# The low product of h on POOL in tiles 0 to 4, and the down weights laid out by DMA transposes

## The chip, the cores and the metric

The kernel runs on the 8 cores of one Trainium2 chip. Each core takes 2 of the 16 sequences and no core talks to another. The time is the device time of the slowest core in microseconds (us), and the time of a kernel is the median over its runs.

## What is computed

```python
def reference(x, ctx, w_gate, w_up, w_down):      # x (16,512,256), ctx (16,64,256)
    x = x + softmax(layernorm(x) @ ctx.T) @ ctx   # per sequence
    z = layernorm(x)
    gate, y = fp4_linear(z, w_gate), fp4_linear(z, w_up)     # 256 -> 704
    h = silu(gate) * y
    return x + fp4_linear(h, w_down)                         # 704 -> 256

def fp4_linear(x, w):       # both operands rounded in blocks of 16 along the contracted dim
    scale = max(max|block| / 6, 1e-12)
    q = nearest of {0,.5,1,1.5,2,3,4,6} to |block / scale|, with the sign, times scale
    return einsum('bsk,nk->bsn', q(x), q(w))
```

## The kernel before

**Tiles and stages.** A core has 1024 rows: 4 pairs q of 2 tiles of 128 rows, so 8 tiles n. For each pair there is attention (`score`, `exps`, `transpose_probs`, `mix`, `add_attention`), then the second layer norm (`squares`, `rstd`, `norm_shift`, `normalise`), then z is rounded to the grid (`z_*`), transposed and multiplied with the gate and up weights (`gate_and_up(n, k)`, three PSUM banks k). The weights are rounded the same way in six pieces, `w_*(0..3)` for gate and up and `w_*(4)`, `w_*(5)` for down.

**A rounded number in two parts.** The rounded integer grid (fp16) is multiplied by a scale kept as a high part (bf16) and a low part (fp16). So z, h and the weights each exist as a high and a low product, and the matmuls add high by high, high by low and low by high.

**One tile of h.** `gate_times_up(n)` (POOL L442 for tiles 1 to 6, DVE L1032 for 0 and 7) makes h (128x704). DVE finds block maxima and scales (`h_block_max` L1037, `h_block_scale`, `h_inverse`), POOL divides (`h_over_scale` L434), ACT takes the magnitude (`h_magnitude` L668), DVE rounds (`h_round_up` L1084, `h_round_back` L1092, which gives `h_grid`). POOL makes the two parts of the scale (`scale_times_exponent` L456, `h_scale_high` L463, `h_scale_low` L471; for tile 7 DVE makes them), and DVE makes both products `h_times_scale(n, 0)` (high) and `h_times_scale(n, 1)` (low), line L1100, which write `h_hl`. PE transposes `h_hl` (`transpose_h(n, part)`, L1473: part 0 is 5 chunks of the high product, part 1 the remaining 6, chunk 5 of which straddles high and low), ACT copies them to `hT` (`save_hT` L675), and PE runs `down(n)`: 17 matmuls of 256 columns (L1492, L1495). Its result is scaled by `h_out` (`out_factor` L447 on POOL) and added to the rows, by ACT `save_down` L681 and POOL `add_down` L452 for tiles 0 to 4, by DVE `add_down` L1108 for 5 to 7. Two tiles share each buffer (`n % 2`).

**The down weights.** `w_times_scale(4, .)` and `w_times_scale(5, .)` (DVE L945) write `dn_hi` and `dn_lo`; `wrap_down` (L951) repeats the first 64 columns of `dn_hi` behind its end. `transpose_dn(0..4)` on PE (L1424, L1428) transposes 34 blocks of 128x128 into PSUM through the two banks that `transpose_h` uses later, and `save_dn(0..4)` on ACT (L634) copies them to `wd`, which `down` reads.

**What sets the order.** Each engine has its own list of operations, written out by hand, and runs it strictly in that order; semaphores make an operation wait for what it reads and for buffers to come free. SP's queue issues the loads and, at the end, five stores, each after the rows are ready. `fill_idle(c)` on PE (L1332) is c matmuls of 512 columns on a tile of zeros that nobody reads; `fill_behind_z(q, c)` is the same after a wait for `zT` of pair q. Both write `down_ps`.

## Time and profile before

| | us |
|---|---|
| median of 2 runs | 99.67 (99.59 to 99.75) |
| the profiled execution, time | 100.14 |
| the profiled execution, span of its slowest core (core 0) | 98.4 |
| spans of the eight cores | 98.4, 96.9, 97.3, 97.1, 98.0, 97.6, 96.9, 98.3 |
| busy on core 0: PE, DVE, ACT, POOL | 89.0, 85.2, 74.7, 65.1 |

The rows are of core 0 where no core is named. PE is TensorE, PEld its weight loads, DVE VectorE, ACT ScalarE, POOL GpSimd, SPq the queue of SyncE. L442 is line 442 of the kernel.

### The profile page before, as it was taken

How to read it: one execution, taken by the hardware profiler on the slowest of the kernel's cores; microseconds unless marked ns; L12 is line 12 of the kernel's file. 1: busy time of each engine (PE TensorE's matmuls, PEld its weight loads, DVE VectorE, ACT ScalarE, POOL GpSimd, SP SyncE). 2: the span in 40 equal slices, each digit the busy share in tenths (PEclk: the TensorE clock that was granted, in tenths of full speed). 3: DMA queues.
4: the chain of work that ended last, by engine and by line, in shares of the span. 5: the costliest groups of instructions: out<-in, count | busy, mean ns of one | idle time of the engine just before them, and what ended most of it. 6: DMA issues, size and time to landing. Idle time of an engine off the chain costs nothing.

```text
span 98.4 us, 2003 instructions; the slowest of 8 cores (96.9 to 98.4 us)
## 1 busy us (share of the span) xinstructions
PE 89.0 (90%) x620; PEld 53.9 (55%) x620; DVE 85.2 (87%) x220; ACT 74.7 (76%) x165; POOL 65.1 (66%) x89
## 2 busy tenths in 40 slices
PE   5998399979988969999699999999999999999990
PEld 1352344745746645555455653566556667788860
DVE  1593889499999999999999999999999999999621
ACT  5025633999999899989999989998579486876530
POOL 6205263279360510887499999999999999994900
PEclk9999958999999999999999999999999999999998
DMA  2979999300000000000000000000000000002062
GB/s 45 240 215 267 297 284 351 140 4 0 3 0 7 0 0 0 0 7 0 0 0 0 0 3 3 0 7 0 0 0 0 10 0 0 0 0 107 7 248 72
DMA packets 2970, 5.69 MB, mean 58 GB/s; under 512 B 336, under 2 KB 720, under 8 KB 2960
## 3 DMA queue, kind: packets, MB, share of 16 engines
q1 hardware_dynamic: 2960, 5.57, 18.7%
q8 instruction: 5, 0.08, 0.4%
q14 instruction: 5, 0.04, 0.1%
HBM read 4.52 MB, written 1.05 MB: 57 GB/s over the span
## 4 chain that ended last, share of the span: by engine, by line
PE 53%; DVE 19%; ACT 9%; DMA 9%; issue 5%; SPq 2%; POOL 1%; DVEq 0%
PE gu_ps L1462 22%; DMA xT_in<-xT_dram 9%; PE down_ps L1492 7%; PE hT_ps L1473 5%; PE gu_ps L1492 4%; PE down_ps L1495 4%; PE down_ps L1332 4%; ACT wgu L625 2%; PE gu_ps L1495 2%; DVE gu_hl L945 2%; PE hT_ps L1424 1%; ACT L648 1%; DVE z L1011 1%; DVE z_grid L1016 1%; SPq L342 1%
## 5 line engine op out<-in xcount | busy, mean ns | idle before, releaser
L1462 PE MATMUL gu_ps<-wgu,zT 128*128 128x512 f16 (+1 forms) x144 | 30.2, 361 | 0.0
L1332 PE MATMUL down_ps<-idle_load 128*128 128x512 f16 x68 | 20.2, 445 | 1.2 <-DVE idle_load L1111 1.2
L1462 PEld LDWEIGHTS gu_ps<-wgu,zT 128*128 128x128 f16 x144 | 13.6, 98 | 13.5 <-issue 0.5
L675 ACT ACTIVATE hT<-hT_ps 128x640 f16<-128x640 f16 (+1 forms) x16 | 11.4, 756 | 4.1 <-PE hT_ps L1473 4.1
L421 POOL TENSOR_TENSOR w_v<-w_v,w_inv 128x704 f32<-128x704 f32 (+3 forms) x5 | 8.8, 1761 | 8.2 <-DVE w_inv L867 8.2
L406 POOL TENSOR_TENSOR ln_rstd<-ln_vareps,minus_half 128x2 f32<-128x2 f32 x8 | 7.1, 883 | 10.7 <-DVE ln_vareps L834 10.4
L434 POOL TENSOR_TENSOR h<-h,h_inv 128x704 f32<-128x704 f32 x8 | 12.8, 1596 | 0.2 <-DVE h_inv L1046 0.2
L1332 PEld LDWEIGHTS down_ps<-idle_load 128*128 128x128 f16 x68 | 7.3, 113 | 9.8 <-issue 4.8
L442 POOL TENSOR_TENSOR h<-up,silu 128x704 f32<-128x704 f32 x6 | 10.3, 1712 | 1.4 <-ACT up L658 1.4
L1492 PE MATMUL down_ps<-wd,hT 128*128 128x256 f16 x55 | 10.4, 274 | 0.0
L648 ACT ACTIVATE silu<-gu_ps,gu_exp 128x256 f32<-128x256 f32 (+1 forms) x16 | 8.7, 557 | 0.8 <-PE gu_ps L1462 0.7
L848 DVE TENSOR_REDUCE w_scale<-w_v 128x32 f32<-128x512 f32 (+3 forms) x6 | 5.4, 909 | 4.0 <-DMA w_v<-w_gu_dram 4.0
L668 ACT ACTIVATE mag_ps<-h 128x704 f32<-128x704 f32 x8 | 6.1, 764 | 2.3 <-POOL h L434 2.2
L1037 DVE TENSOR_REDUCE h_max<-h 128x44 f32<-128x704 f32 x8 | 7.7, 966 | 0.1
L1092 DVE SCALAR_TENSOR_TENSOR h_grid<-mag_ps,h 128x704 f16<-128x704 f32 x8 | 7.1, 889 | 0.1
L1495 PE MATMUL down_ps<-wd,hT 128*128 128x256 f16 (+1 forms) x30 | 7.1, 274 | 0.0
L1084 DVE SCALAR_TENSOR_TENSOR h<-mag_ps,h 128x704 f32<-128x704 f32 x8 | 7.0, 870 | 0.0
L1473 PE MATMUL hT_ps<-ident,h_hl 128*128 128x128 f16 x88 | 6.7, 219 | 0.0
L658 ACT ACTIVATE up<-gu_ps,gu_exp 128x256 f32<-128x256 f32 (+1 forms) x12 | 6.7, 555 | 0.0
L1473 PEld LDWEIGHTS hT_ps<-ident,h_hl 128*128 128x128 f16 x88 | 5.8, 98 | 1.2 <-DVE h_hl L1100 0.4
L1492 PE MATMUL gu_ps<-wd,hT 128*128 128x256 f16 x33 | 6.3, 274 | 0.0
L1355 PE MATMUL mag_ps<-ctxT_c,xT_in 128*128 128x64 f32 x32 | 4.4, 280 | 2.0 <-DMA xT_in<-xT_dram 2.0
(134 smaller groups left out, 205.0 us busy)
## 6 DMA issues: line engine op xcount, KB each, us to landing
x_in<-x_dram SPq DMA_DIRECT2D x4, 256.0 KB, 9.9
xT_in<-xT_dram SPq DMA_DIRECT2D x4, 256.0 KB, 10.1
out_dram<-x SPq DMA_DIRECT2D x3, 256.0 KB, 2.3
w_v<-w_dn_dram SPq DMA_DIRECT2D x2, 352.0 KB, 10.1
w_v<-w_gu_dram SPq DMA_DIRECT2D x2, 256.0 KB, 3.2
w_v<-w_gu_dram SPq DMA_DIRECT2D x1, 512.0 KB, 7.4
w_v<-w_gu_dram SPq DMA_DIRECT2D x1, 384.0 KB, 8.9
out_dram<-x SPq DMA_DIRECT2D x2, 128.0 KB, 1.9
```

The lines of the kernel that those rows point to most:

```text
L406: pool.tensor_tensor(ln_rstd[i][:], ln_vareps[i][:], minus_half[:], ALU.pow).then_inc(ln_rstd_ready[which], 1)
L421: pool.tensor_tensor(v, v, over_pairs(w_inv[:, own(k)], c), ALU.mult).then_inc(w_v_ready[k], 1)
L434: pool.tensor_tensor(v, v, over_h_blocks(h_inv[:, n]), ALU.mult).then_inc(h_v_ready[n], 1)
L442: pool.tensor_tensor(h[n % 2][:], up[n % 2][:], silu[n % 2][:], ALU.mult).then_inc(h_ready[n], 1)
L648: act.activation(by_chunk(silu[n % 2][:])[:, c, :], gate_view()[:, c, :], ACT.Silu, scale=gu_exp[:, 0:1]).then_inc(silu_ready[part], 1)
L675: act.activation(hT[n % 2][:, chunks[0]:chunks[-1] + 1, :].rearrange("p c n -> p (c n)"), hT_bank(part)[:, 0:len(chunks) * P], ACT.Copy).t ...
L1037: dve.tensor_reduce(h_max[:, n, :, 0:HB // ODD], h_blocks(h[n % 2][:]).rearrange("p j (a b) t -> p a b j t", a=ODD), AX_XY, ALU.max, apply ...
L1332: pe.matmul(down_ps[:], idle_load[:, 0:P], idle_load[:], start=True, stop=True)
L1462: last = pe.matmul(gu_ps[:, a * P:b * P], zT[q][:, t, zh, c, :], wgu[:, wh, c, a * P:b * P], start=(i == 0), stop=(i == len(steps) - 1))
L1473: last = pe.transpose(hT_bank(part)[:, m * P:(m + 1) * P], h_hl[n % 2][:].rearrange("p h f -> p (h f)")[:, ch * P:(ch + 1) * P], ident16[:])
L1492: last = pe.matmul(down_view(n), hT[n % 2][:, ch, :], wd[:, ch, :], start=(ch == 0), stop=(ch == HC - 1))
L1495: pe.matmul(down_view(n), hT[n % 2][0:rows, ch, :], wd[0:rows, HC + ch, :], start=False, stop=False)
```

## The change

1. POOL gets an `h_times_scale`, used for the low product of tiles 0 to 4 (`LOW_ON_POOL`); DVE keeps all high products and the low ones of tiles 5 to 7.
2. `transpose_dn` and `save_dn` go. SP issues six DMA transposes after its loads, once `dn_hi` is wrapped, both low products of the down weights are there and the end of `dn_lo` is zeroed. `down(0)` waits for them.
3. The lists of all four engines are put in another order. In front of and among the PE work the numbers of fill matmuls change: 62 `fill_idle` and 6 `fill_behind_z` become 75 and 12.

```diff
-        dn_lo = sb("dn_lo", [P, KC, F], F16)
+        dn_lo = sb("dn_lo", [P, KC, F + HALF], F16)
+        LOW_ON_POOL = (0, 1, 2, 3, 4)
 # SP, behind the loads
+            def transpose_dn(c):
+                hi = dn_hi[:, c, :]
+                lo = dn_lo[:, c, :]
+                at = slice(c * P, (c + 1) * P)
+                sp.dma_start_transpose(out=wd[:, 0:LC, at], in_=hi[:, 0:LC * P]).then_inc(wd_loaded, 16)
+                sp.dma_start_transpose(out=wd[:, LC:HC, at], in_=hi[:, LC * P - F:HC * P - F]).then_inc(wd_loaded, 16)
+                sp.dma_start_transpose(out=wd[:, HC:HC + LC, at], in_=lo[:, 0:LC * P]).then_inc(wd_loaded, 16)
+            sp.wait_ge(dn_padded, 1)
+            sp.wait_ge(dn_wrapped, 1)
+            sp.wait_ge(w_lo_ready, PIECES)
+            transpose_dn(0)
+            transpose_dn(1)
 # POOL
+            pool.memset(dn_lo[:, :, F:F + HALF], 0.0).then_inc(dn_padded, 1)
+            def h_times_scale(n, hl):
+                pool.wait_ge(h_grid_ready, n + 1)
+                pool.wait_ge(h_scale_lo_ready, n + 1)
+                if n >= 1 and n - 1 not in LOW_ON_POOL:
+                    pool.wait_ge(h_lo_ready, n)
+                if n >= 2:
+                    pool.wait_ge(hT_ready, 2 * (n - 1))
+                pool.tensor_tensor(rows_of_pairs(h_hl[n % 2][:, hl, :], 1), rows_of_pairs(h_grid[n % 2][:], 1),
+                                   over_pairs(h_scale_lo[:, n], 1), ALU.mult).then_inc(h_lo_ready, 1)
 # PE
@@ def transpose_h
-                    pe.wait_ge(wT_saved, GU_B + DN_B)
+                    pe.wait_ge(wT_saved, GU_B)
@@ def down
                 if n == 0:
                     pe.wait_ge(zT_saved, PAIRS)
+                    pe.wait_ge(wd_loaded, 16 * 3 * KC)
```

POOL's list behind `add_attention(3, .)`, before and after (gtu is `gate_times_up`, hos `h_over_scale`, zos `z_over_scale`, zsh and zsl `z_scale_high` and `z_scale_low`, ste `scale_times_exponent`, hsh and hsl `h_scale_high` and `h_scale_low`, of `out_factor`, add `add_down`, half `half_of_down_exponent`, LOW the new product):

```text
before: rstd(1,2) rstd(1,3) gtu1 hos0 zos2 zsh2 hos1 ste0 hsh0 zsl2 hsl0 gtu2 zos3 zsh3 half of0 hos2 zsl3
        hsh1 of1 ste1 gtu3 hsl1 gtu4 hos3 ste2 hsh2 hsl2 hos4 ste3 hsh3 gtu5 hsl3 gtu6 hos5 hsh4 of2 of3
        hos6 hsh5 ste4 hsl4 ste5 hsl5 add0 ste6 hsh6 hos7 of4 of5 add1 hsl6 add4 add3 of6 of7 add2
after:  rstd(1,2) hsh0 of0 ste0 rstd(1,3) gtu1 hsl0 hos0 zos2 zsh2 hos1 zsh3 zsl2 hsh1 gtu2 zsl3 zos3 LOW0
        hos2 gtu3 ste1 hsl1 LOW1 hsh2 ste2 gtu4 hsl2 ste3 hos3 hsh3 LOW2 hsl3 of1 hos4 gtu5 LOW3 gtu6 hos5
        hsh4 of2 of3 ste4 hos6 hsl4 hsh5 LOW4 ste5 hsl5 hos7 hsh6 of4 add1 ste6 hsl6 of5 add0 add2 add3 of6
        add4 of7
```

In the new list `half_of_down_exponent` stands ahead of `z_scale_high(1)`. PE's list, cut:

```diff
-            fill_idle(10)
+            fill_idle(28)
             center_ctx()
-            fill_idle(12)
+            fill_idle(4)
             score(0)
-            fill_idle(9)
+            fill_idle(10)
             transpose_probs(0)
...
             gate_and_up(0, 2)
+            spread_exponents(1)
             mix(3)
-            spread_exponents(1)
-            fill_behind_z(0, 6)
             gate_and_up(1, 0)
             gate_and_up(1, 1)
             gate_and_up(1, 2)
+            fill_behind_z(0, 5)
             transpose_z(1)
-            transpose_dn(0)
-            transpose_dn(1)
             gate_and_up(2, 0)
             gate_and_up(2, 1)
+            fill_behind_z(1, 2)
             gate_and_up(2, 2)
+            fill_behind_z(1, 1)
             gate_and_up(3, 0)
-            transpose_dn(2)
-            transpose_dn(3)
             gate_and_up(3, 1)
+            gate_and_up(3, 2)
+            fill_behind_z(1, 2)
             transpose_z(2)
-            transpose_dn(4)
-            gate_and_up(3, 2)
+            fill_behind_z(2, 2)
             gate_and_up(4, 0)
...
             gate_and_up(5, 2)
+            transpose_h(1, 1)
             down(0)
```

On DVE the low product of piece 5 of the weights, `w_times_scale(5, 1)`, moves from ahead of `z_block_max(2)` to behind `z_times_scale(2, 1)`; the five low products of h go; the rest of the list changes places by a few operations. In the tail DVE runs, in both kernels, `h_times_scale(5,1)`, `h_times_scale(6,0)`, `h_round_up(7)`, `h_scale_high(7)`, `h_round_back(7)`, `h_times_scale(6,1)`, `h_times_scale(7,0)`, and later `h_times_scale(7,1)`.

## Rows read from the trace of the kernel before

**Rows 1.** The page, busy time in the span, and GB/s in 40 slices
```profile
PE 89.0 (90%) x620; PEld 53.9 (55%) x620; DVE 85.2 (87%) x220; ACT 74.7 (76%) x165; POOL 65.1 (66%) x89
GB/s 45 240 215 267 297 284 351 140 4 0 3 0 7 0 0 0 0 7 0 0 0 0 0 3 3 0 7 0 0 0 0 10 0 0 0 0 107 7 248 72
```
**Rows 2.** One window of core 0: PE, PEld, DVE, ACT, POOL busy; clock
```profile
72.00:80.00 8.00, 8.00 (x63) 4.97 (x62) 7.88 (x18) 5.64 (x11) 8.00 (x10) 1.00 0.01 3
```
**Rows 3.** The chain that ended last: start us, us, what; first and last PE-bound steps
```profile
48.61 1.07 PE hT_ps L1424 x16
...
95.76 0.48 DVE x L1108
```
**Rows 4.** The cores: span and mean granted TensorE clock
```profile
core 0: 98.4 us, clock 0.979
core 1: 96.9 us, clock 1.000
...
core 5: 97.6 us, clock 1.000
```
**Rows 5.** Timeline of PE, core 0: start us, us, what, idle before it
```profile
11.46 1.22 PE L1355 MATMUL mag_ps<-ctxT_c,xT_in 128*128 128x64 f32 x8 [2.03 <-DMA xT_in<-xT_dram]
12.47 3.72 PE L1332 MATMUL down_ps<-idle_load 128*128 128x512 f16 x9
```
**Rows 6.** Timeline of PE, core 3, the same nine fills
```profile
11.84 2.10 PE L1332 MATMUL down_ps<-idle_load 128*128 128x512 f16 x9
```
**Rows 7.** Timeline of DVE, core 0
```profile
18.64 0.17 DVE L834 TENSOR_SCALAR ln_vareps<-rows_squares 128x2 f32<-128x2 f32 x1 [1.35 <-ACT z_mag L696]
```
**Rows 8.** Groups by line: xcount, busy us, mean ns
```profile
L634 ACT ACTIVATE wd<-hT_ps 128x1024 f16<-128x1024 f16 (+1 forms) x5 | 4.3, 895 | 0.0
L1424 PE MATMUL hT_ps<-ident,dn_hi 128*128 128x128 f16 x22 | 1.6, 220 | 0.4 <-DVE dn_hi L951 0.4
L1428 PE MATMUL hT_ps<-ident,dn_lo 128*128 128x128 f16 (+1 forms) x12 | 1.0, 221 | 0.0
```
**Rows 9.** The tile h_hl: ns min/median/max, first and last start
```profile
L1100 DVE TENSOR_TENSOR h_hl<-h_grid,h_scale_lo x8: 512/568/827, 58.0 to 91.7; 128x704 f16<-128x704 f16 x8
```
**Rows 10.** Groups of POOL by form: operations on 704 columns
```profile
L434 POOL TENSOR_TENSOR h<-h,h_inv 128x704 f32<-128x704 f32 x8 | 12.8, 1596 | 0.2 <-DVE h_inv L1046 0.2
...
L421 POOL TENSOR_TENSOR w_v<-w_v,w_inv 128x704 f32<-128x704 f32 x2 | 3.4, 1683 | 2.3 <-DVE w_inv L867 2.3
```
**Rows 11.** Timeline of POOL, core 0
```profile
48.49 1.69 POOL L442 TENSOR_TENSOR h<-up,silu 128x704 f32<-128x704 f32 x1 [1.41 <-ACT up L658]
...
54.40 0.27 POOL L456 TENSOR_TENSOR h_scaled<-h_scale,h_expinv 128x44 f32<-128x44 f32 x1
...
75.65 1.68 POOL L442 TENSOR_TENSOR h<-up,silu 128x704 f32<-128x704 f32 x1
77.29 1.81 POOL L434 TENSOR_TENSOR h<-h,h_inv 128x704 f32<-128x704 f32 x1
...
84.56 0.65 POOL L463 TENSOR_TENSOR h_scale_hi<-h_scale,h_expinv 128x88 bf16<-128x88 f32 x1
85.44 1.53 POOL L434 TENSOR_TENSOR h<-h,h_inv 128x704 f32<-128x704 f32 x1 [0.23 <-DVE h_inv L1046]
```
**Rows 12.** Timeline of DVE, the low product of tile 3
```profile
77.02 0.69 DVE L1100 TENSOR_TENSOR h_hl<-h_grid,h_scale_lo 128x704 f16<-128x704 f16 x1
```
**Rows 13.** Timelines of core 0: six fills, a product of z, the start of down(0)
```profile
42.09 1.47 PE L1332 MATMUL down_ps<-idle_load 128*128 128x512 f16 x6
...
56.33 0.57 DVE L1023 TENSOR_TENSOR z_hl<-z_grid,z_scale_lo 128x512 f16<-128x512 f16 x1
...
67.19 0.27 PE L1492 MATMUL down_ps<-wd,hT 128*128 128x256 f16 x1
```
**Rows 14.** The page, DMA issues: KB each, median us to landing
```profile
w_v<-w_dn_dram SPq DMA_DIRECT2D x2, 352.0 KB, 10.1
...
out_dram<-x SPq DMA_DIRECT2D x2, 128.0 KB, 1.9
```

More of the change, by code:

```diff
@@ L507, in _ @@
             rstd(0, 1)
+            w_over_scale(3)
             w_over_scale(4)
-            w_over_scale(3)
             rstd(1, 0)
@@ L521, in _ @@
             rstd(1, 2)
+            h_scale_high(0)
+            out_factor(0)
+            scale_times_exponent(0)
             rstd(1, 3)
             gate_times_up(1)
+            h_scale_low(0)
             h_over_scale(0)
@@ L527, in _ @@
             h_over_scale(1)
-            scale_times_exponent(0)
-            h_scale_high(0)
+            z_scale_high(3)
             z_scale_low(2)
-            h_scale_low(0)
+            h_scale_high(1)
             gate_times_up(2)
+            z_scale_low(3)
             z_over_scale(3)
-            z_scale_high(3)
-            half_of_down_exponent()
-            out_factor(0)
+            h_times_scale(0, 1)
             h_over_scale(2)
-            z_scale_low(3)
-            h_scale_high(1)
-            out_factor(1)
-            scale_times_exponent(1)
-            gate_times_up(3)
-            h_scale_low(1)
-            gate_times_up(4)
-            h_over_scale(3)
-            scale_times_exponent(2)
-            h_scale_high(2)
-            h_scale_low(2)
+            gate_times_up(3)
+            scale_times_exponent(1)
+            h_scale_low(1)
+            h_times_scale(1, 1)
+            h_scale_high(2)
+            scale_times_exponent(2)
+            gate_times_up(4)
+            h_scale_low(2)
+            scale_times_exponent(3)
+            h_over_scale(3)
+            h_scale_high(3)
+            h_times_scale(2, 1)
+            h_scale_low(3)
+            out_factor(1)
             h_over_scale(4)
-            scale_times_exponent(3)
-            h_scale_high(3)
             gate_times_up(5)
-            h_scale_low(3)
+            h_times_scale(3, 1)
             gate_times_up(6)
@@ L558, in _ @@
             out_factor(3)
+            scale_times_exponent(4)
             h_over_scale(6)
+            h_scale_low(4)
             h_scale_high(5)
-            scale_times_exponent(4)
-            h_scale_low(4)
+            h_times_scale(4, 1)
             scale_times_exponent(5)
             h_scale_low(5)
-            add_down(0)
-            scale_times_exponent(6)
-            h_scale_high(6)
-            h_over_scale(7)
-            out_factor(4)
-            out_factor(5)
-            add_down(1)
-            h_scale_low(6)
-            add_down(4)
+            h_over_scale(7)
+            h_scale_high(6)
+            out_factor(4)
+            add_down(1)
+            scale_times_exponent(6)
+            h_scale_low(6)
+            out_factor(5)
+            add_down(0)
+            add_down(2)
             add_down(3)
             out_factor(6)
+            add_down(4)
             out_factor(7)
-            add_down(2)
         @block.scalar
@@ L743, in _ @@
             save_gu(3)
+            normalise(1, 0)
+            save_zT(0)
             save_probsT(3)
[L745 to L746 removed]
             normalise(1, 1)
@@ L1238, in _ @@
             h_round_back(0)
+            wrap_down()
             z_round_up(2)
             z_round_back(2)
+            z_inverse(3)
+            h_round_up(1)
             z_times_scale(2, 0)
             z_times_scale(2, 1)
-            h_row_top(1)
-            z_inverse(3)
-            h_round_up(1)
-            h_exponent(0)
-            h_times_scale(0, 1)
+            w_times_scale(5, 1)
             h_block_max(2)
@@ L1251, in _ @@
             h_times_scale(0, 0)
-            h_exponent(1)
             h_round_back(1)
             h_row_top(2)
-            h_exponent_inverse(1)
+            z_round_up(3)
             h_exponent_inverse(2)
-            h_exponent(2)
-            z_round_up(3)
+            h_round_up(2)
             z_round_back(3)
+            h_times_scale(1, 0)
             z_times_scale(3, 0)
-            z_times_scale(3, 1)
-            h_round_up(2)
             h_round_back(2)
@@ L1496, in down @@
                 last.then_inc(down_ready, 1)
+            fill_idle(28)
+            center_ctx()
+            fill_idle(4)
+            score(0)
             fill_idle(10)
-            center_ctx()
-            fill_idle(12)
-            score(0)
-            fill_idle(9)
             transpose_probs(0)
@@ L1573, in _ @@
             transpose_h(3, 0)
+            transpose_h(3, 1)
             down(2)
-            transpose_h(3, 1)
             transpose_h(4, 0)
```

302 lines of the change are left out of this document (138 added, 164 removed).

## The prediction

> **What bounds the kernel now.** I read the page's busy times first [rows 1]: PE 90%, DVE 87%, POOL only 66% of the span. By them POOL looks free to take work. The windows say otherwise: in 8 us of the second half [rows 2] PE and POOL are busy 8.00 us and DVE 7.88, while ACT has 2.4 us to spare; the windows on both sides, from 48 to 88 us, look alike. POOL's 66% is an average over a nearly idle first half and a full second one. The chain that ended last [rows 3] runs on PE alone from 48.61 to the last addition at 95.76, so PE sets the end, but with DVE and POOL level with it. In the first half the chain goes through DVE and ACT. There one thing stands out in the view of the cores [rows 4]: core 0 has clock 0.979 and a span of 98.4, as cores 4 and 7 are below 1 (98.0 and 98.3), and the five others, at 1.000, lie between 96.9 and 97.6. The timeline shows why: PE idles 2.03 us for `xT`, and then nine fills take 3.72 us on core 0 [rows 5] against 2.10 on core 3 [rows 6]; that is the step from 2.4 to 1.2 GHz. `transpose_probs(0)` stands behind them, and DVE idles 1.35 us a little later [rows 7].
>
> All durations are of the profiled execution, whose time was 100.14 with a span of 98.4. The median of the runs is 99.67, 0.47 below it. I work out a shift and put it on 99.67.
>
> **The front.** 28 fills ahead of `center_ctx` and 4 behind it, for 10 and 12, leave PE busy until `xT` is there: ten at the slow start end near 5.6, eighteen more at 2.10/9 = 0.23 us [rows 6] near 9.8, then the centring (1 us) and four fills (0.9), 11.7, against the 11.46 at which `score(0)` began [rows 5]. So the clock should not fall on any core. Worth: from core 0 to the slowest of the undisturbed cores 98.4 - 97.6 = 0.8 us, to their middle (97.1) 1.3 [rows 4]. I take 1.0. If the clock falls anyway it is 0; the extra fills cost nothing there, since PE waits for the same DMA.
>
> **Down weights off PE and ACT.** ACT loses five copies, 4.3 us [rows 8], but ACT is the engine with time to spare, so nothing by itself. PE loses 34 transposes, 1.6 + 1.0 = 2.6 us [rows 8], and gets six more fills behind z (12 for 6) at 1.47/6 = 0.245 us [rows 13], 1.5 us. `gate_and_up(1)` no longer stands behind six fills (1.47), but it still waits for `gate_times_up(0)`, and `mix(3)` now stands behind `spread_exponents(1)`; I count 0.8 us of earlier start for it and for `up(1)`, between 0 and 1.47. Later `gate_and_up(3, 2)` is no longer there to bridge the copy of zT(2), and PE meets other copies of ACT too early: I estimate 2.9 us of new waiting, between 0 and 3. `transpose_h(1, .)`, 0.6 us, has come ahead of `down(0)`. So `down(0)`, now at 67.19 [rows 13], starts at 67.19 - 1.0 - 0.8 - 2.6 + 1.5 + 0.6 + 2.9 = 67.8. What is left behind it lasts as before less the moved transposes: 95.76 - 67.19 - 0.6 = 28.0 [rows 3, 13]. PE alone would end near 95.8, no sooner than now.
>
> **Low product on POOL.** DVE loses five operations of at least 0.51 us (median 0.57) [rows 9], about 3 us. It is not what ends last then. POOL gets five. No row has this operation on POOL. The nearest is `w_over_scale` with the same access pattern on 704 columns of f32, 1.68 us; `h_over_scale` takes 1.60 on as many [rows 10]. Its operands are 2-byte here: half the bytes would make it 0.85 if bytes set the price. The bounds are 0.5 (what DVE needs [rows 9]) and 1.8 (`h_over_scale` with a collision [rows 11]). The two rows agree within 5% for different patterns, so the count of elements seems to set the price, and I take 1.65: 5 x 1.65 = 8.25 us more.
>
> POOL's full stretch runs from `gate_times_up(1)` at 48.49 to the end of `h_over_scale(7)`, 85.44 + 1.53 = 86.97 [rows 11]: 38.5 us with 0.4 idle. Out of it go seven small operations, moved ahead of its start or behind its end: `scale_times_exponent`(0) and (6), `h_scale_high`(0) and (6), `half`, `out_factor(0)`, `add_down(0)`; the first starts at 54.40 and the last at 84.56 [rows 11], and they take 3.75 together. Ports: the low product of DVE at 77.02 begins inside POOL's operation of 75.65, takes 0.69 instead of 0.51, and POOL's next one takes 1.81 instead of 1.53 [rows 9, 11, 12]. So an operation of DVE that meets one of POOL costs both: 0.28 us on POOL. Three of the five that leave were lengthened so: 0.9 less (0 to 1.4). The stretch becomes 38.5 + 8.25 - 3.75 - 0.9 = 42.1. It starts 1.0 (front) + 0.8 earlier, 46.7, and ends at 88.8, 1.8 later than now. With 0.5 for the product it ends 3.9 sooner than now, with 1.8 and no relief 3.5 later.
>
> The Trainium skill (SBUF — State Buffer, "Who interferes with whom") says that a DVE instruction with two SBUF inputs and a GpSimd instruction that reads SBUF exclude each other, whoever issues first. By that rule each product on POOL also holds up DVE's high products, and the relief of 0.9 may be given back: the stretch would end at 89.7. By its opposite, no exclusion at all, there would be neither relief nor loss. The trace agrees with the rule at 77 us.
>
> **The tail.** `h_over_scale(7)` is followed, as now, by magnitude, rounding, two products, transposes and `down(6)`, `down(7)`: 95.76 - 86.97 = 8.8 us. New is that `h_scale_high(6)` stands behind it on POOL, and DVE's `h_times_scale(6, 0)`, which needs it, ahead of `h_round_up(7)`: short operations, mostly hidden under ACT's magnitude. I add 0.1. Shift +1.9: **101.6 us**.
>
> **The DMA transposes.** SP waits for `w_times_scale(5, 1)`, now behind `z_times_scale(2, 1)`, which began at 56.33 [rows 13] and took 0.57; with one product more (0.5) and the front gain, 56.4. Behind SP's wait stand only the stores, wanted 30 us later. The six transposes move 2 x 2176 columns of 128 x 2 bytes, 1.11 MB. No row shows one. Low bound: the highest rate of a slice, 351 GB/s [rows 1], and one store's 1.9 us [rows 14]: 3.2 + 1.9 = 5.1. High bound: three times 352 KB, one behind another at the 10.1 us of the loaded queue [rows 14], 30. I take 8, nearer the unloaded rows, as the queue is empty then: there at 64.4, needed at 67.8. Hidden, with 3 us to spare, and since POOL holds the end back, 5.
>
> The Trainium skill (VectorE: DVE Perf Modes, "The three transpose paths") gives 1309 ns for a 128x128 block by DMA; one after another 34 blocks would take an estimated 44.5 us and `down(0)` could not start before 101, an end near 129. The same skill (Advanced Engine Details and Errata, "X-Bar Transpose (TRN2)") calls transposes as fast as regular DMAs, an estimated 3 us for 1.11 MB at 350 GB/s. No run so far shows which.
>
> **Rivals and chances.** The forecast, POOL as the bound, +1.9: 0.42.
>
> PE sets the end as now, the product on POOL costs near 0.9 or its collisions less: PE's new waits are 2 us of the 2.9, and the end comes 0.9 sooner: 98.8. For it: PE heads the chain now. Against: POOL has no idle time to give. 0.24.
>
> Faster: DVE is the engine that paces the tiles now (7.88 of 8.00), it loses 3 us, PE 1.1 net, POOL's price is low and PE's new waits don't come. PE then ends 2.9 sooner, 96.8. 0.14.
>
> Transposes late, a transfer that becomes the bound: it decides from 97.7 - 28.0 = 69.7 at `down(0)`, that is 13.3 us for the six. With 17 us it starts at 73.4 and ends 28.0 later, 101.4 for 95.8: 105.3. 0.17. Within it, 0.03 for blocks served one after another, at three times 10.1 us or more an end above 115.
>
> That the change doesn't do what it says: POOL's products finish but DVE must wait for them as `h_round_back(n + 2)` waits for `h_lo(n)`, so that DVE only trades work for waiting. It gives the forecast's time, since POOL already sets it; 0.03, counted with it.
>
> The measurement tells about 2% from no change, 97.7 to 101.7. The forecast's own range, 100.4 to 103, lies on both sides of it, half each; so faster 0.14, same 0.46, slower 0.40. The range that holds 8 of 10 runs from 97.3 to 104.3.
>
> **What would show it.** Right: nine fills or ten at 0.23 us on every core and all clocks at 1.000; the POOL product at 1.5 to 1.8 us; POOL without idle time from 46.7 to 88.8 and DVE with several us of idle time ended by POOL; the chain through POOL and then the tail; last transpose landed before 67. Wrong: a product under 1 us, PE gaps at `down(0)` ended by a DMA, a chain still wholly on PE, or a start of `gate_times_up(1)` later than 47.5.

## The result, and the profile after

| | before | changed |
|---|---|---|
| median of the runs beside each other | 99.89 us (10 runs) | 108.94 us (11 runs) |
| ratio | | 1.087, 95% interval 1.081 to 1.093 |
| profiled execution, its span | 100.14, 98.4 (core 0) | 108.55, 106.7 (core 5) |
| `gate_times_up(1)` starts on POOL | 48.49 | 52.00 |
| from there to the end of `h_over_scale(7)` (POOL's stretch) | 38.48 | 43.15 |
| from there to the end of the span | 11.43 | 11.55 |

The change makes the kernel 8.7% slower; 1.9 us were forecast, it is 9. Some executions are slower, whatever the kernel, with a lower clock on one die or both: medians include them (as the profiled executions of b2, c2 and c5), ratios leave them out, and "none" stands in the table of the experiments where too few others were left.

The last three lines of the table split the slowest core's span: 8.3 us more are +3.5 in front of the stretch (forecast -1.8), +4.7 in it (forecast +3.6) and +0.1 behind it (forecast +0.1).

The page of the changed kernel: busy time, and the granted clock in 40 slices of 2.7 us; against [rows 1] no engine is busy for a larger share of the span than before.
```profile
PE 93.7 (88%) x605; PEld 55.7 (52%) x605; DVE 87.9 (82%) x215; ACT 71.7 (67%) x160; POOL 69.4 (65%) x95
PEclk9999999985557999999999999999999999999999
```
The cores, against [rows 4]: six of eight lost the clock, where in the kernel before three had.
```profile
core 0: 104.1 us, clock 0.967
core 1: 104.3 us, clock 1.000
...
core 5: 106.7 us, clock 0.952
core 6: 104.2 us, clock 0.967
core 7: 102.4 us, clock 1.000
```
**The front.** PE's timeline of core 5: start, duration, what, idle time before it.
```profile
1.18 8.54 PE L1346 MATMUL down_ps<-idle_load 128*128 128x512 f16 x28 [1.18 <-DVE idle_load L1130]
...
11.56 1.10 PE L1369 MATMUL mag_ps<-ctxT_c,xT_in 128*128 128x64 f32 x8
12.50 2.32 PE L1346 MATMUL down_ps<-idle_load 128*128 128x512 f16 x10
...
22.28 0.38 PE L1379 MATMUL mag_ps<-ident,probs 128*64 128x128 f32 x2 [1.82 <-issue]
...
25.31 1.81 PE L1369 MATMUL mag_ps<-ctxT_c,xT_in 128*128 128x64 f32 x8
27.05 2.07 PE L1390 MATMUL mag_ps<-ctx_rows,probsT 64*128 64x256 f32 x4
29.05 4.59 PE L1346 MATMUL down_ps<-idle_load 128*128 128x512 f16 x11
```
The old dip is gone as forecast: `score(0)` has no wait at 11.56, and the ten fills behind it go at 0.23 us each [rows 5, 6]. But PE idles 1.82 us for `probs` ahead of 22.28, and then the clock falls to 1.2 GHz. Core 7 has the same idle time and keeps 2.4 GHz; what the clock costs is the difference in its rows:
```profile
24.12 1.13 PE L1390 MATMUL mag_ps<-ctx_rows,probsT 64*128 64x256 f32 x4
25.18 2.55 PE L1346 MATMUL down_ps<-idle_load 128*128 128x512 f16 x11
```
The clock costs 2.0 us on the eleven fills, and 0.9 on `mix(1)` in front of them.

Why `probs(1)` is late stands in the timelines of DVE, POOL and ACT on core 5:
```profile
19.20 0.29 DVE L972 TENSOR_REDUCE s_max<-mag_ps 128x2 f32<-128x128 f32 x1
19.41 1.78 DVE L884 TENSOR_SCALAR w_inv<-w_recip 128x88 f32<-128x88 f32 x1
21.11 0.15 DVE L977 SCALAR_TENSOR_TENSOR s_bias<-s_max,ln_rstd 128x2 f32<-128x2 f32 x1
```
```profile
19.32 3.62 POOL L437 TENSOR_TENSOR w_v<-w_v,w_inv 128x768 f32<-128x768 f32 x2
```
```profile
21.29 0.41 ACT L625 ACTIVATE probs<-mag_ps,s_bias,ln_rstd 128x64 f32<-128x64 f32 x1 [2.14 <-DVE s_bias L977]
```
`w_inverse(4)`, an operation on 88 columns that takes 0.19 us elsewhere, takes 1.78. It starts 0.09 us behind the start of POOL's `w_over_scale(3)` and lasts until that ends (two operations of some 1.8 us stand in the row). The new lists run `w_inverse(3)` early and `w_over_scale(3)` ahead of `(4)`, so POOL starts just before `score_bias(1)` and what stands in front of it. On core 1 it meets `score_bias(1)` itself:
```profile
18.97 3.47 POOL L437 TENSOR_TENSOR w_v<-w_v,w_inv 128x768 f32<-128x768 f32 x2
...
19.12 1.70 DVE L977 SCALAR_TENSOR_TENSOR s_bias<-s_max,ln_rstd 128x2 f32<-128x2 f32 x1
```
Two columns take 1.70 us. On four cores it is this operation (1.69 to 1.73 us), on the other four `w_inv` (1.77 to 1.84); in the kernel before `s_bias` takes at most 0.16 us on any core, and `w_inv` 0.22 on core 0. The Trainium skill (SBUF — State Buffer, "Who interferes with whom") calls the port pair that the two engines share an exclusive lock, and says that the order of issue decides who blocks, not the shape of the operation. By that rule the price is what is left of POOL's operation, whatever the size of DVE's, and these rows agree: 1.70 us for two columns and 1.78 for 88.

**The stretch.** PE's waits on core 5 between `gate_times_up(1)` and `down(0)`, which now starts at 75.01:
```profile
53.76 2.76 PE L1459 MATMUL gu_ps<-wgu,zT 128*128 128x512 f16 x12 [1.62 <-ACT zT L660]
...
62.55 0.61 PE L1437 MATMUL down_ps<-ident,z_hl 128*128 128x128 f16 x8 [0.41 <-issue]
...
64.27 0.61 PE L1346 MATMUL down_ps<-idle_load 128*128 128x512 f16 x2 [1.12 <-ACT zT L660]
...
70.38 0.45 PE L1470 MATMUL hT_ps<-ident,h_hl 128*128 128x128 f16 x5 [1.08 <-DVE h_hl L1119]
```
They add up to 4.2 us; the forecast allowed 0 to 3. Two windows of core 5 (columns as in [rows 2]) show who is full when: from 56 to 64 us DVE and POOL, from 72 to 80 PE and POOL.
```profile
56.00:64.00 8.00, 6.75 (x40) 3.24 (x38) 7.93 (x14) 4.85 (x9) 8.00 (x10) 1.00 0.00 0
72.00:80.00 8.00, 8.00 (x62) 5.00 (x61) 6.55 (x16) 5.73 (x11) 8.00 (x12) 1.00 0.13 25
```
POOL's groups (busy, mean ns | idle) and its two ends, against [rows 10, 11]. The product costs 1.57 us (1.65 forecast); the gate's product has gone from a mean of 1.71 us to 1.95 and `h_over_scale` from 1.60 to 1.54.
```profile
L450 POOL TENSOR_TENSOR h<-h,h_inv 128x704 f32<-128x704 f32 x8 | 12.3, 1540 | 0.5 <-DVE h_inv L1063 0.5
L458 POOL TENSOR_TENSOR h<-up,silu 128x704 f32<-128x704 f32 x6 | 11.7, 1947 | 0.6 <-ACT up L680 0.6
...
L467 POOL TENSOR_TENSOR h_hl<-h_grid,h_scale_lo 128x704 f16<-128x704 f16 x5 | 7.9, 1572 | 0.1
```
```profile
52.00 1.88 POOL L458 TENSOR_TENSOR h<-up,silu 128x704 f32<-128x704 f32 x1
...
93.63 1.52 POOL L450 TENSOR_TENSOR h<-h,h_inv 128x704 f32<-128x704 f32 x1 [0.21 <-DVE h_inv L1063]
```
**The transposes.** The tile `dn_lo`: SP's time for an issue, and the page's median from issue to landing.
```profile
L381 SPq DMA_TRANSPOSE wd<-dn_lo x2: 1257/1389/1521, 66.6 to 70.7; - x2
...
DMA to landing us min/median/max: 2.8/3.1/3.3
```
Each holds SP some 1.3 us and lands 3 us after its issue; six take about 10 us from 63.95 on.

### The profile page after: what moved, and what is told of

Same layout as the page of the kernel before. It is cut to its first block, busy times and chain, and to the rows that moved or that the text cites. A ratio compares the mean times of both kernels' runs of the same rounds, so it can differ in the third digit from the quotient of the medians.

```text
span 106.7 us, 1976 instructions; the slowest of 8 cores (102.4 to 106.7 us)
## 1 busy us (share of the span) xinstructions
PE 93.7 (88%) x605; PEld 55.7 (52%) x605; DVE 87.9 (82%) x215; ACT 71.7 (67%) x160; POOL 69.4 (65%) x95
## 4 chain that ended last, share of the span: by engine, by line
PE 51%; ACT 15%; DMA 10%; issue 8%; DVE 6%; SPq 5%; POOL 3%; ACTq 0%; POOLq 0%; DVEq 0%
PE gu_ps L1459 17%; DMA ctx_rows<-ctx_dram 10%; PE down_ps L1346 9%; PE down_ps L1490 5%; PE gu_ps L1490 4%; ACT wgu L656 4%; PE hT_ps L1470 3%; PE mag_ps L1390 3%; PE down_ps L1493 3%; ACT silu L670 2%; POOL h L450 2%; PE mag_ps L1369 2%; SPq L343 2%; PE gu_ps L1493 2%; ACT z L619 2%
## 5 line engine op out<-in xcount | busy, mean ns | idle before, releaser
L1459 PE MATMUL gu_ps<-wgu,zT 128*128 128x512 f16 (+1 forms) x144 | 30.9, 361 | 2.4 <-ACT zT L660 1.9
L1346 PE MATMUL down_ps<-idle_load 128*128 128x512 f16 x87 | 27.0, 451 | 2.3 <-DVE idle_load L1130 1.2
L1346 PEld LDWEIGHTS down_ps<-idle_load 128*128 128x128 f16 x87 | 9.3, 113 | 14.5 <-issue 7.4
L450 POOL TENSOR_TENSOR h<-h,h_inv 128x704 f32<-128x704 f32 x8 | 12.3, 1540 | 0.5 <-DVE h_inv L1063 0.5
L458 POOL TENSOR_TENSOR h<-up,silu 128x704 f32<-128x704 f32 x6 | 11.7, 1947 | 0.6 <-ACT up L680 0.6
L445 POOL TENSOR_TENSOR z<-z,z_inv 128x512 f32<-128x512 f32 x3 | 3.6, 1216 | 8.6 <-DVE z_inv L1003 8.6
L467 POOL TENSOR_TENSOR h_hl<-h_grid,h_scale_lo 128x704 f16<-128x704 f16 x5 | 7.9, 1572 | 0.1
```

The source lines that it names most:

```text
L450: pool.tensor_tensor(v, v, over_h_blocks(h_inv[:, n]), ALU.mult).then_inc(h_v_ready[n], 1)
L458: pool.tensor_tensor(h[n % 2][:], up[n % 2][:], silu[n % 2][:], ALU.mult).then_inc(h_ready[n], 1)
L467: pool.tensor_tensor(rows_of_pairs(h_hl[n % 2][:, hl, :], 1), rows_of_pairs(h_grid[n % 2][:], 1), over_pairs(h_scale_lo[:, n], 1), ALU.mul ...
L1346: pe.matmul(down_ps[:], idle_load[:, 0:P], idle_load[:], start=True, stop=True)
L1459: last = pe.matmul(gu_ps[:, a * P:b * P], zT[q][:, t, zh, c, :], wgu[:, wh, c, a * P:b * P], start=(i == 0), stop=(i == len(steps) - 1))
```

## The experiments

Times are medians beside the runs of before on the same chip. "Stretch" is, as above, from the start of `gate_times_up(1)` to the end of `h_over_scale(7)` on POOL, which leaves the front out; "start" is that of `gate_times_up(1)`. Both are given over the eight cores of the profiled execution. Where the ratio is none, the text rests on the start and the stretch.

| run | time, us | ratio to before | start | stretch |
|---|---|---|---|---|
| a1_old_front | 106.6 | 1.063 (1.056-1.069) | 46.7-48.5 | 43.3-44.9 |
| a2_new_front | 103.6 | none | 49.8-51.8 | 38.4 |
| a3_bridge | 106.3 | 1.060 (1.057-1.064) | 47.2-48.2 | 43.4-45.0 |
| a4_low_on_dve | 113.8 | 1.137 (1.133-1.141) | 48.1-51.2 | 48.4-48.8 |
| b1_product_alone | 109.1 (106.1-109.9) | none | 46.7-48.8 | 44.7 |
| b2_dma_alone | 99.9 | 0.999 (0.994-1.005) | 47.0-51.4 | 38.4 |
| b3_first_dip_gone | 99.3 | 0.985 (0.975-0.995) | 46.4-47.3 | 38.4 |
| b4_dma_and_dip_gone | 99.9 | 0.992 (0.987-0.998) | 46.9-48.7 | 38.4 |
| c1_short_product | 106.1 | 1.057 (1.049-1.065) | 47.2-48.5 | 43.7-44.1 |
| c2_wrap_early | 108.7 | none | 47.8-48.9 | 45.4-46.4 |
| c4_small_ops_moved | 100.6 | 1.005 (1.001-1.009) | 46.7-48.1 | 38.3 |
| c5_small_ops_and_dma | 101.0 | 1.005 (1.001-1.009) | 47.1-52.5 | 38.3 |
| e1_both_old_order | 107.2 | 1.069 (1.055-1.082) | 46.7-49.3 | 44.7 |
| e2_gate_up_bridges_zT | 106.1 | 1.062 (1.054-1.069) | 47.3-48.2 | 43.4-44.5 |
| e3_bridge_and_short_product | 105.9 | 1.057 (1.047-1.067) | 47.3-47.8 | 43.7-45.4 |
| e4_no_fills_behind_z | 107.1 | 1.070 (1.064-1.076) | 47.2-49.8 | 43.5-45.2 |
| f1_dve_lighter_short_product | 104.4 | 1.050 (1.038-1.062) | 47.4-48.2 | 42.7 |
| f2_dve_lighter_full_product | 105.1 | 1.057 (1.045-1.070) | 47.1-48.5 | 42.7-44.0 |

### The front: the order, and the clock

**a1_old_front** is the changed kernel with the old lists up to these entries, and **a2_new_front** the kernel before with the new ones up to there:
```
gate_and_up(0, 2)  silu_of_gate(0, 1)  gate_times_up(0)  rstd(1, 1)
```


> The kernel after, with the lists of all four engines in the order of before up to the first tile of gate and up (on PE up to gate_and_up(0, 2)); everything behind that as after. Theory: the profiled times split into a start of gate_times_up(1) that is 3.5 us later on the slowest core (52.0 for 48.5), a stretch of POOL that is 4.7 us longer (43.15 for 38.48), and the rest. If the new order of the first part causes the first, gate_times_up(1) starts near 48 here, no core shows its clock at 1.2 GHz between 20 and 30 us, and the time is near 104.5 to 105.5, halfway down. Rival: the late start comes from what stands behind the cut (the list around mix(3) and half_of_down_exponent), then it starts at 50 or later and the time stays near 107 to 109.

> The reverse: the kernel before, with only the first part of the lists in the order of after (products of h on DVE, transposes on PE). Theory: the first part alone makes it slower, by 2 to 4 us, to 102 to 104, with six or so cores at 1.2 GHz from about 20 us on, and POOL's stretch stays at 38.5. Rival: the first part is harmless by itself, then it stays at 99 to 100.5.

The new front alone costs the kernel before 3.3 us (103.58 for 100.25; its four runs lie between 102.4 and 104.5) with a stretch unchanged at 38.4; the old front gives the changed kernel 2.3 back. All eight cores of a2_new_front have clocks of 0.949 to 0.966, and on all of them PE idles 1.7 to 2.1 us ahead of `transpose_probs(1)`. In a1_old_front it idles there 0.7 us at most, and neither `s_bias` nor `w_inv` exceeds 0.22 us.

**a3_bridge** covers that idle time:
```diff
             score(1)
-            fill_idle(6)
+            fill_idle(14)
             transpose_probs(1)
```


> The kernel after with fill_idle(14) for fill_idle(6) ahead of transpose_probs(1), eight matmuls on zeros more, in the 1.8 us in which PE stands idle at about 20 us. Theory: the idle time lets the clock fall to 1.2 GHz, which costs the slowest core about 3 us; with the gap filled the clock stays at 2.4 GHz on every core and the time falls by 2.5 to 3.5 us, to 105.5 to 106.5; gate_times_up(1) then starts at 47.5 to 48.5 everywhere. Rival: the clock is only a passenger, the late start comes from scores and maxima that come late in DVE's list; then the clocks are at 1 and the time stays within 1 us of 108.9.

Clocks are 0.996 or more on all cores, the start is at 47.2 to 48.2, and the kernel gains 2.7 us. Eight matmuls of no use pay 2.7 us: that part is the price of the clock. That the idle time comes from POOL's `w_over_scale(3)` was read in the rows above, and not tried by itself.

**b3_first_dip_gone** does in the kernel before only what the change does about its first dip:
```diff
-            fill_idle(10)
+            fill_idle(28)
             center_ctx()
-            fill_idle(12)
+            fill_idle(4)
             score(0)
-            fill_idle(9)
+            fill_idle(10)
```


> The kernel before with the fills of the first stage of the changed one alone: 28 ahead of center_ctx, 4 ahead of score(0), 10 behind it, in place of 10, 12 and 9. The forecast took 1.0 us for the dip of the clock at 12 to 16 us. Theory: gate_times_up(1) starts 0.8 to 1.3 us earlier than in the run of before on the same core (46.2 to 47.5), time 98.7 to 99.3. Rival (PE was not what the front waited for, or the dip only moves to a later idle stretch): same start within 0.4, time 99.5 to 100.5, or a new stretch at 1.2 GHz behind 20 us.

All clocks 0.999 or more, the start 0.7 us earlier on the middle core, the time 1.5% down (0.5 to 2.5%). This part of the forecast, 1.0 us, was right, and this kernel has the lowest ratio of all.

### The two parts, each alone in the old order

**b1_product_alone**, with the wait that orders DVE's low product of tile 5 behind POOL's:
```diff
-            h_times_scale(n, 1)       # DVE, n = 0 to 4
             h_scale_low(n)            # POOL; tile 0: out_factor(0)
+            h_times_scale(n, 1)       # POOL
```


> The kernel before with one part of the change alone: POOL multiplies the rounded h by the low part of its scale in tiles 0 to 4, each placed behind h_scale_low of its tile (tile 0 behind out_factor(0)); front, transposes on PE and the order of everything else stay as before. Theory (POOL works nearly without a pause from gate_times_up(1) to h_over_scale(7), so each product counts there): the stretch of 38.4 us grows by 5 x 1.6 = 8 us less the waits that the products fill, at most 3.75 us by the profile of before: 42.7 to 46.4, the time 104 to 108, gate_times_up(1) starting where it did (47 to 48.5). Rival (the growth of the stretch in the changed kernel came from its new waits and the transposes, the products lie in POOL's waits): stretch under 41, time under 103.

The stretch is 44.7 on all eight cores, 6.2 more. POOL's time in it, from each start to the next without the idle time, adds up from the timelines: products +7.4, `h_scale_high` and `scale_times_exponent` -1.8, `h_scale_low` +0.7, all others and idle time -0.1. So where POOL has no idle time each product counts, and the small operations, which now meet DVE less, give back about 1 (that the meetings are the cause is read from their lengths alone). DVE has time then (core 5):
```profile
72.00:80.00 8.00, 5.84 (x41) 3.28 (x39) 5.26 (x12) 4.94 (x10) 7.68 (x10) 1.00 0.00 0
```
**b2_dma_alone** has the transposes alone, **b4_dma_and_dip_gone** with the fills of b3_first_dip_gone.
```diff
-            transpose_dn(i)           # PE, i = 0 to 4
-            save_dn(i)                # ACT
+            transpose_dn(c)           # SP, DMA, c = 0, 1
```


> The kernel before with the other part alone: the down weights are laid out by six DMA transposes on SP's queue, transpose_dn and save_dn gone, nothing put in their place. Theory (they lie beside POOL's stretch, which sets the end): stretch 38.4 within 0.5, time 99.5 to 100.5, down(0) later than before but not what sets the end. Rival 1 (the transposes' landing holds down(0) and with it hT's banks, h_hl and DVE): stretch 40 or more, time 102 or more. Rival 2 (ACT and PE freed of 4.3 and 2.6 us feed POOL earlier): stretch 37.5 or less, time 99 or less. Rival 3 (the gaps that the transposes leave on PE let its clock fall): granted clock 0.97 or less on most cores, fills and gate_and_up at twice their length there.

> The kernel before with both: DMA transposes for the down weights, and the fills 28, 4 and 10. If both theories hold (the transposes cost nothing, the dip 1 us): 98.7 to 99.5, faster than both kernels by 0.5 to 1.2 us. If the fills don't move the start of gate_times_up(1): as the DMA transposes alone.

0.999 (0.994 to 1.005): the transposes cost nothing where they start in time (the first of `dn_lo` is issued at 54.2 us on core 5, for 66.6 in the changed kernel), and taking 2.6 us off PE and 4.3 off ACT gives nothing either: PE waits 1.12 us for the copy of zT(1) on core 0 where it had transposed. The stretch is the same. With the fills they are no better than the fills alone.

**e1_both_old_order** is b1 and b2 together.

> Both parts of the change in the order of the kernel before: the product on POOL in tiles 0 to 4 as in b1_product_alone, and the DMA transposes as in b2_dma_alone. Theory (the product costs POOL 6.2 us of its stretch, the transposes nothing): gate_times_up(1) as before, stretch 44.7, time 106 to 107, as b1_product_alone within 0.5 on its clean cores, and as a3_bridge. Rival (PE and ACT freed of the transposes soften it): stretch 43.5 or less.

Stretch 44.7 again on every core: the content of the change, without its order, is the product's 6.2 us and nothing else. What the new order buys stays open: e1 stands at 1.069 and a3_bridge, the new order with the clock up, at 1.060, and their intervals overlap.

### What holds the new order

**a4_low_on_dve** puts the low products back on DVE in the new order:
```diff
-        LOW_ON_POOL = (0, 1, 2, 3, 4)
+        LOW_ON_POOL = ()
             h_times_scale(n, 0)       # DVE, n = 0 to 4
+            h_times_scale(n, 1)
```


> The kernel after with the five low products back on DVE, each right behind the high product of its tile. Theory: they make POOL's stretch from gate_times_up(1) to the end of h_over_scale(7) 4.7 us longer; without them it is 36 to 37.5 us for 43.15 and the time falls by 4 to 6 us, to 103 to 105. Rival: the stretch is paced by PE's list with its fills and waits for zT, or by DVE; then POOL only idles instead, the stretch stays above 41 and the time above 107.

My theory fell: 113.8, not 103 to 105. POOL is idle and waits 6.4 us for `h_inv`; two of the low products last as long as POOL's operations beside them:
```profile
64.89 1.84 DVE L1114 TENSOR_TENSOR h_hl<-h_grid,h_scale_lo 128x704 f16<-128x704 f16 x1
...
80.58 2.00 DVE L1114 TENSOR_TENSOR h_hl<-h_grid,h_scale_lo 128x704 f16<-128x704 f16 x1
```
The run mixes the product's share with where I put it, ahead of DVE's other work, and with new dips of the clock. So the next one leaves the product where it is.

**c1_short_product** is a3_bridge with the product cut to 88 of 704 columns (the low part of seven eighths of h is zero in tiles 0 to 4); `low`, `grid` and `scale` stand for its three operands:
```diff
-                pool.tensor_tensor(low, grid, scale, ALU.mult)
+                at = slice(0, 1)
+                pool.tensor_tensor(low[:, :, at, :], grid[:, :, at, :], scale[:, :, at, :], ALU.mult)
```


> The changed kernel with 14 fills for 6 ahead of transpose_probs(1) (as in a3_bridge, so that the clock stays up), and POOL's low product cut to 88 of its 704 columns in tiles 0 to 4 (the other columns of that half of h_hl are zeros written once at the start; so the low part is left out of seven eighths of h there). It measures what the product's 7.75 us are worth in the new order. Theory (POOL sets the pace from gate_times_up(1) on): the stretch falls from 43.2-44.7 us by most of 5 x 1.2 = 6 us, until something else waits: 38 to 40 us, time 100 to 102. Rival (PE, ACT and DVE in the new order are late as well, with waits for zT, h_hl and down's copies): stretch 41.5 or more, time over 103, POOL's idle time in the stretch up from 2.8 us to 6 or more.

The rival was right. The product falls from 7.75 to 1.88 us, and POOL's idle time in the stretch rises to 7.9; the stretch stays at 43.8 on average for 44.1. On core 0:
```profile
80.41 1.67 POOL L460 TENSOR_TENSOR h<-up,silu 128x704 f32<-128x704 f32 x1 [3.99 <-ACT up L682]
...
89.45 1.52 POOL L452 TENSOR_TENSOR h<-h,h_inv 128x704 f32<-128x704 f32 x1 [1.76 <-DVE h_inv L1065]
```
Where PE stands tells the place. From the start of `gate_times_up(1)` to that of `down(0)`, and from there to the last addition of the chain, over the eight cores:

| | to `down(0)` | from there to the last addition |
|---|---|---|
| before | 18.7 | 28.5-28.6 |
| b1_product_alone (old order) | 19.8 | 34.1 |
| changed | 23.0 on five cores, 24.5 on three | 29.0-29.2 |
| c1_short_product | 23.6-23.9 | 29.0 |
| f1_dve_lighter_short_product | 22.6 | 29.0 |

The old order with the product loses 5.5 us behind `down(0)`, where POOL sets the pace. The new order loses 4.3 to 5.8 us ahead of it, with the product whole or short, and behind it lasts 29.0 either way, PE busy nearly throughout.

The three late cores of the changed kernel have other reasons: two more meetings and one late transfer. On cores 1 and 3 `z_times_scale(3, 1)`, which `transpose_z(3)` waits for, takes 1.94 us for 0.42 on the six others (core 1):
```profile
68.83 1.67 POOL L458 TENSOR_TENSOR h<-up,silu 128x704 f32<-128x704 f32 x1
...
68.84 1.94 DVE L1040 TENSOR_TENSOR z_hl<-z_grid,z_scale_lo 128x512 f16<-128x512 f16 x1
```
On core 2 PE waits 1.30 us at `down(0)`, where a transpose took up to 5.3 us to land. In c1 the same product takes 1.07 to 1.10 us on all eight cores, since the short product has moved POOL ahead; so this may hide some 0.7 us of what c1 saves (the difference to 0.42, an estimate), but not the 6 us of the product.

**c2_wrap_early** starts the transposes 7 us earlier in a3_bridge:
```diff
             w_times_scale(5, 0)
+            w_times_scale(5, 1)
+            wrap_down()
...
-            wrap_down()
...
-            w_times_scale(5, 1)
```


> The changed kernel with the 14 fills of a3_bridge, and DVE's w_times_scale(5, 1) and wrap_down() moved ahead, right behind w_times_scale(5, 0), so that SP starts the DMA transposes some 7 us earlier. Theory (where the clock stays up, down(0) waits for the transposes 0.2 to 1.75 us, PE is late by that, and gate_times_up(6) waits for its up): down(0) without a wait on all cores, POOL's idle time in the stretch 1.1 in place of 2.6 to 3.1 us, stretch 43.2 on all cores, time 1.0 to 1.5 us below a3_bridge (106.3): 104.8 to 105.3. Rival (the two operations delay z and h on DVE by 0.7 us and that goes into the stretch, or transposes earlier only collide elsewhere): time 106 or more.

On core 1 `down(0)` waits for nothing, and the kernel is slower by 2.4 us (108.7 for 106.3, its runs from 107.9 to 110.0): DVE's `w_times_scale(5, 1)` now meets POOL's `gate_times_up(1)`.
```profile
48.30 1.99 DVE L962 TENSOR_TENSOR dn_lo<-w_grid,w_scale_lo 128x704 f16<-128x704 f16 x1
```
1.99 us for 0.51, ahead of `h_inverse(0)`, and the stretch is 1.6 us longer on average. Whatever the earlier transposes gain is less than this meeting costs.

**e2_gate_up_bridges_zT** takes PE's wait for the copy of zT(2) out of a3_bridge, **e3_bridge_and_short_product** out of c1_short_product, and **e4_no_fills_behind_z** leaves out all twelve fills behind z.
```diff
             gate_and_up(3, 1)
-            gate_and_up(3, 2)
-            fill_behind_z(1, 2)
             transpose_z(2)
-            fill_behind_z(2, 2)
+            gate_and_up(3, 2)
```


> The changed kernel with the 14 fills of a3_bridge, gate_and_up(3, 2) put back behind transpose_z(2) as in the kernel before, and the four fills around them (fill_behind_z(1, 2) and (2, 2)) left out. Theory 1 (PE's waits set the new order's pace, the product is hidden): PE loses the wait of 1.1 us for zT(2) and 0.9 us of fills, stretch 42.5 to 43.5 for 44.6, time 104.3 to 105.3 for 106.3. Theory 2 (POOL's products set it while they are whole): stretch 44.2 or more, time within 0.4 of a3_bridge. Theory 3 (DVE sets it): the wait only moves to h_hl, same time.

> c1_short_product (POOL's product on 88 of 704 columns, the rest of that half zeros) with the edit of e2_gate_up_bridges_zT. If PE's wait was what stood behind the product as a second bound: stretch 41 to 42.5 for 43.7, time 103.8 to 105 for 106.1. If DVE is the second bound: as c1_short_product within 0.4.

> The changed kernel with the 14 fills of a3_bridge and none of the 12 fills behind z. If PE's work sets the pace: the fills cost 12 x 0.22 = 2.6 us of it, at most 1.5 in the stretch, time 104.8 to 105.8. If PE only waits in their place: gate_times_up(1) at the same time, stretch 44 to 45, time as a3_bridge (106.3), or slower by a clock that falls in the second half (granted clock 0.97 or less, gate_and_up at twice its length there).

All three give nothing outside the scatter between cores (e2 0.3 us of stretch on average). e4's granted clocks are 0.968 to 0.984 on all cores, for 0.996 or more in a3_bridge, and it is 0.8 us slower: the fills behind z hold the clock. In e2 the wait moves one step ahead, to the transposes of `z_hl` (core 1), where 0.42 had been; DVE's second product of z(2) ends there at 57.85:
```profile
57.95 0.61 PE L1437 MATMUL down_ps<-ident,z_hl 128*128 128x128 f16 x8 [1.81 <-issue]
```
The row names no releaser, but PE starts 0.1 us behind that end here as in a3_bridge: it waits for DVE, whatever is put in between.

**f1_dve_lighter_short_product** and **f2_dve_lighter_full_product** are e3 and e2 with three products of DVE on an eighth of their columns (the rest of those low parts is cleared once at the start):
```diff
+  at = slice(0, 1 if k == PIECES - 1 and hl else HALVES)   # w_times_scale(5, 1)
+  at = slice(0, 1 if q >= 2 and hl else HALVES)            # z_times_scale(2, 1), (3, 1)
```


> e3_bridge_and_short_product, and three products of DVE cut to an eighth of their columns: w_times_scale(5, 1), z_times_scale(2, 1) and z_times_scale(3, 1) (the rest of those low parts is zeros). They took 1.47, 0.52 and 0.42 to 0.9 us there; some 2.2 us less work on DVE, 1.7 of it ahead of 66 us. If DVE sets the pace of the new order once POOL has slack: stretch 41.7 to 42.7 for 43.74, time 104 to 105 for 105.85. If it is neither DVE nor POOL (PE's sum of work and its wait for h_hl): stretch 43.4 or more.

> e2_gate_up_bridges_zT (POOL's product whole) with the same three cuts of DVE. If DVE alone sets the new order's pace: stretch 1 us or more below the 43.4 to 44.5 of e2_gate_up_bridges_zT. If POOL with its whole product is the other wall, close behind: under 0.5 us less, POOL's idle time in the stretch down to 1 us or less, 43.0 to 43.5 on all cores.

With the product short the stretch is 42.7 on all eight cores, 1.0 less than 43.74, and all of it ahead of `down(0)` (22.6 for 23.6): DVE sets the pace there. The cut of `z_times_scale(3, 1)` itself gave nothing: on 64 columns it took 1.39 to 1.41 us on all eight cores, beside a `gate_times_up` of POOL (core 0):
```profile
66.64 1.40 DVE L1048 TENSOR_TENSOR z_hl<-z_grid,z_scale_lo 128x64 f16<-128x64 f16 x1
```
With it whole it is 42.7 to 44.0, on average 43.2 for 43.8: with POOL's product whole another 0.5 comes on top, so POOL is the other wall, close by.

### Is POOL the bound of the kernel before?

**c4_small_ops_moved** moves four small operations out of the stretch in b3_first_dip_gone, as the change does; **c5_small_ops_and_dma** adds the DMA transposes.
```diff
+            half_of_down_exponent()
             rstd(1, 3)
...
-            add_down(0)
-            scale_times_exponent(6)
-            h_scale_high(6)
             h_over_scale(7)
+            h_scale_high(6)
+            scale_times_exponent(6)
+            add_down(0)
```


> The kernel before with the fills of b3_first_dip_gone and four small operations of POOL moved out of its full stretch as the change does: half_of_down_exponent ahead of rstd(1, 3), and h_scale_high(6), scale_times_exponent(6) and add_down(0) behind h_over_scale(7); no product on POOL. They take 2.0 us in the stretch. Theory (POOL's stretch sets the end in the kernel before): stretch 36.4 to 37, time 1.0 to 2.0 us under b3_first_dip_gone (99.3): 97.3 to 98.3. Rival (PE and DVE are as late as POOL: h_over_scale(7) waits for h_inv(7) already, and the chain runs on PE): stretch 38 to 38.4, POOL's idle time in it up by the same 2 us, time 98.9 to 99.5.

> c4_small_ops_moved with the DMA transposes in place of transpose_dn and save_dn. If PE is the bound once POOL has slack, the 2.6 us of transposes off PE and 4.3 us of copies off ACT show here for the first time: 1 to 2 us below c4_small_ops_moved, 97 to 98. If DVE is the bound, as c4_small_ops_moved within 0.4.

The rival again: POOL gets 1.9 us of slack and idles through it, `h_over_scale(7)` now waiting 2.11 us for `h_inv` where it waited 0.23 [rows 11]:
```profile
84.88 1.52 POOL L434 TENSOR_TENSOR h<-h,h_inv 128x704 f32<-128x704 f32 x1 [2.11 <-DVE h_inv L1046]
```
and with PE and ACT relieved as well (c5) the stretch is still 38.3, `h_inv` still what POOL waits for. So in the kernel before POOL's wall and that of DVE, whose `h_inv` it waits for, stand at the same place. Both are slower than b3_first_dip_gone (1.005 for 0.985): behind the stretch the span goes on for 12.3 us on core 2 of c4, for 11.4 on core 7 of b3.

## Why the prediction was wrong

101.6 us were forecast in a range of 97.3 to 104.3; it is 108.9, outside it. The likeliest case had the direction right. Two of its steps failed: the front, and the bound of the stretch.

1. **The front, -1.8 forecast, +3.5 measured: the step that failed most.** "The clock should not fall on any core" was worked out for the first dip alone, and there it held (b3: 1.5%). The step never asked what the new order puts on POOL beside `score_bias(1)`, though it had the rows of such a meeting [rows 9, 12]. It took 0.28 us from them as the price; ahead of 22 us it was POOL's whole operation, 1.6 us, then PE's idle time and the clock: 2.7 us of the time (a3). The start at 52.0 is the sign of being wrong that it had named (later than 47.5).
2. **0.8 us for `gate_and_up(1)` ahead of the fills: nothing.** With the clock up (a3) the start is 47.2 to 48.2 for 47.0 to 48.5 before, though the first dip is gone; with the old front 46.7 to 48.5. On the middle core a3 starts at 47.9 and b3 at 46.9, with the same first fills: so some 1.0 us of the late start is not the clock's, and no run splits it further.
3. **The product, 1.65 us: right within 0.1** (1.55 from start to start in the stretch, 1.52 alone). In the old order the forecast's terms would have given 38.5 + 8.25 - 0.9 = 45.9, and b1 shows 44.7.
4. **POOL as the bound of the stretch: half right, and this is the step that failed in the stretch.** 42.1 were forecast as a sum over POOL, 43.15 on core 5 and 43.2 to 44.8 on all came out. The terms of the sum held: five products 7.75, all small operations 4.9 less (3.75 forecast, with part of the 0.9 of relief), `h_over_scale` and z 0.5 less, the gate's products 1.45 more by meetings with DVE, idle time 0.9 more. But c1 shows that the sum doesn't set the time in the new order: without nearly all of the product it is as long. Adding to POOL costs nearly in full in the old order (b1), taking from it gives nothing there (c4); a full engine is only a wall on one side.
5. **PE's new waits, "2.9 us, between 0 and 3": too small.** The four rows add up to 4.2, and `down(0)` comes 23.0 us behind `gate_times_up(1)` for the forecast's 67.8 - 46.7 = 21.1; what is left behind it lasts 29.0 for 28.0. "PE alone would end near 95.8" was thus 2.9 us short from `gate_times_up(1)` on: 46.7 + 23.0 + 29.0 is 98.7. In the new order this wall stands above POOL's.
6. **DVE, "not what ends last then": wrong ahead of `down(0)`.** It loses five low products, but the down weights' last product and wrap move in (1.7 us), and its high products beside POOL lengthen (3.2 to 4.7 us for six, b1 to a3). f1 shows what two of its products are worth there: 1.0 us.
7. **The tail, +0.1: right** (11.55 for 11.43).
8. **The transposes hidden: right in what counts.** 10 us for 8 forecast, started at 63.95 for 56.4 on core 5. Where the clock stays up, `down(0)` waits 0.2 to 1.8 us for them on some cores (a3), and `gate_times_up(6)` with it; that is the spread of 43.4 to 45.0 between cores. In the changed kernel they cost 1.30 us on core 2, on the late core 5 nothing. The forecast had set two statements of the Trainium skill against each other. By the 1309 ns for a block of 128x128 (VectorE: DVE Perf Modes, "The three transpose paths") the 34 blocks would take an estimated 44.5 us one after another. By "as fast as regular DMAs" (Advanced Engine Details and Errata, "X-Bar Transpose (TRN2)") they would take an estimated 3 us. The runs show 10: nearer the second, at a third of its rate.

Open is what in the new lists makes DVE's `z_hl` and `h_hl` late beyond the 1 us of f1: the stretch with both engines lightened is still 42.7 for 38.4. The timelines point at one place, which no run tried. `transpose_z(3)` needs both products of z(3). On core 0 of the kernel before they follow each other, and the second ends 15.9 us behind the start of `gate_times_up(1)`:
```profile
63.60 0.44 DVE L1023 TENSOR_TENSOR z_hl<-z_grid,z_scale_hi 128x512 f16<-128x512 f16 x1
63.96 0.41 DVE L1023 TENSOR_TENSOR z_hl<-z_grid,z_scale_lo 128x512 f16<-128x512 f16 x1
```
The new list puts `h_round_back(2)`, `h_block_max(3)` and `h_block_scale(3)` between them, and the second ends at 21.7 us in c1 and at 20.6 in f1, where `down(0)` follows at 23.6 and 22.6. The lists can't be swapped engine by engine, since each depends on the others' order, so no run tells the queue that does it.
